# Causal triangle on GpSimd, a mask product in two maxima units, projections spread over a batch pair, and extra broad products in the router

## The chip, the cores and the metric

The kernel runs on one core of a Trainium2 chip. The metric is the device time of one execution in microseconds; the time before is the median of three runs. A core has a matrix engine (TensorE, PE in the profile, with PEld for its weight loads), a vector engine (VectorE, DVE), an activation engine (ScalarE, ACT), a general engine (GpSimd, POOL) and a queue engine that issues transfers (SyncE, SP). They run side by side, each in the order of its own program, and meet at semaphores.

## The reference

A block of three steps on x of shape 32 x 256 x 128 in fp32:

```python
x = x + 0.5 * ffn(layernorm(x))
x = x + attention(layernorm(x))
x = x + 0.5 * ffn(layernorm(x))
```

`ffn` routes each of the 8192 tokens to one of four groups by a softmax-free router (sigmoid, top 1), mixes that group's two experts (top 2 of 2, normalised), each `silu(x W_gate) * (x W_up)` of width 256, then a down projection. `attention` has 16 heads of width 8, a scale, biases on all projections, and this mask on the scores (true is masked):

```python
idx = arange(256); blk = idx // 64 * 64
qb, kb = blk[:, None], blk[None, :]
masked = (qb >= kb) & (idx[None, :] - idx[:, None] - 2 * (kb - qb) >= 1)
```

So a query sees all keys of later 64-token blocks, none of earlier ones, and inside its own block the keys up to its own place.

## The kernel before

The program has five stages on every engine: `router`, `sort(0)`, `ffn(0)`, `attention`, `sort(1)` and `ffn(1)` (the second router's logits are made inside attention).

In `router`, TensorE takes groups of four tiles of 128 tokens: it waits for the load of x, transposes the four tiles (line 1182), and multiplies the transposes of the group before by the router weights, 12 columns a tile (line 1190). ScalarE copies both results out (lines 655, 658) and, in groups 12 and 14, casts the expert weights to a high half (lines 662, 665), from which GpSimd makes the low half (line 527). VectorE makes layer-norm statistics meanwhile and scales the logits at the end (line 869). GpSimd writes the constants first: two identities, then iotas and masks, among them `mask_qk` (fp32, queries on partitions, added by VectorE) and `mask_kq` (bf16, keys on partitions, four copies side by side, added by TensorE).

`sort` and `ffn` group tokens by expert group in slots of 128, fetch rows by indirect transfers, and run gate, up, transposes and down on TensorE.

`attention` runs over 32 batches, two to a pair, in one order that is written out by hand for each engine. `b` is the batch, `n` its pair, `u` which of the two, `r` which of the two sets of stacks. Per pair TensorE transposes the normalised rows (`xn_transposes`, line 1285), then makes Q, K (`project`, line 1290) and V (`project_v`, line 1295), all through one PSUM bank, bank A. `use_xnT`, `use_q`, `use_k`, `use_v` and `use_nm` say as which use of that bank each comes. ScalarE evacuates each (`evac_*`), GpSimd splits Q and K into three bf16 parts (`split`, lines 576 to 582, a cast and a subtraction twice) and places V (`place_v`), SP sends the parts to DRAM (`write_parts`) and reads them back as stacks (`read_stack`). GpSimd also adds the output bias to the rows (line 598).

For each batch there are twelve units of maxima, three for each group of four heads. TensorE multiplies into one of three banks (`unit_max`, lines 1315 and 1320); VectorE adds the mask and takes the maximum of each head in one custom instruction, followed by a read of its accumulator (`maxima`, line 1065). Unit k = 2 of a group is the diagonal unit of the second half of the queries: four heads of 128x128. The negated maxima go through TensorE (line 1304), ScalarE and SP into the stacks of Q two batches ahead.

Then come the twelve units of scores (`unit_scores`). TensorE first writes the mask into the bank, identity times `mask_kq` (line 1330, 256 columns, for k < 2; line 1338, 512 columns, for k = 2) and adds the products to it. ScalarE takes the exponential into `prob1` or `prob0` (`exps`, line 761), which counts `st_free`. `weigh_values` (lines 1358 and 1361) waits for the third exponential of its group and multiplies by V into bank PV. It stands one group later in TensorE's order: group 0 after the scores of group 1, and so on; group 2 after the scores of group 3, and group 3 at the start of the next batch's iteration, straight behind it. `prob1` and `prob0` hold two groups.

In an iteration with u = 1 TensorE makes V of the next pair at the start and transposes, Q and K for three pairs ahead behind groups 0, 1 and 2; the iteration with u = 0 makes none. VectorE normalises the four tiles for that (`norm_pair`, line 1052) first in the same iteration. PE and VectorE write the iterations out one by one; SP, GpSimd and ScalarE run the middle of them in a hardware loop.

Of the kernel before, what the change touches and what calls it, by code (L numbers as in the profile page):

```python
# [21 lines left out]
P = 128  # L22
# [4 lines left out]
BLK = 64  # L27
# [31 lines left out]
def macaron(nc, x, wq, bq, wk, bk, wv, bv, wo, bo, attn_scale, macro_w, micro_w, gate_w, up_w, down_w, out,  # L59
            row_dram, x1_dram, part_dram):  # L60
    with ExitStack() as ctx:
# [15 lines left out]
        mask_kq = sb("mask_kq", [P, 4 * P], BF16)  # L77
# [24 lines left out]
        part_no = sb("part_no", [P, 1])  # L102
# [66 lines left out]
        const_done = sem("const_done")  # L169
        stacks_ready = sem("stacks_ready")  # L170
# [63 lines left out]
        st_free = sem("probs_ready")  # L234
        pv_done = sem("pv_done")
# [45 lines left out]

        def first(n):
            return isinstance(n, int) and n == 0

        def use_xnT(n):
            return 4 * n if isinstance(n, int) and n < 3 else 6 * n - 4

        def use_q(n):
            return use_xnT(n) + 1

        def use_k(n):
            return use_xnT(n) + 2

        def last(n):
            return isinstance(n, int) and n == PAIRS - 1

        def use_v(n):
            if first(n):
                return 3
            return 6 * n + 4 if last(n) else 6 * n + 7  # L300

        def use_nm(n, u):
            if first(n):
                return (7, 11)[u]
            if isinstance(n, int) and n >= PAIRS - 2:
                return 6 * n + 6 + 2 * u - 3 * (n - PAIRS + 2)
            return 6 * n + 6 + 5 * u
# [13 lines left out]
        def stages(i, v):  # L321
# [14 lines left out]
        def attention_loop(eng, iteration):  # L336

            for v in range(4):
                iteration(0, v)
            with eng.Fori(1, BATCH // 4 - 2) as i:  # L340
                for v in range(4):
                    iteration(i, v)
            for i in range(BATCH // 4 - 2, BATCH // 4):
                for v in range(4):
                    iteration(i, v)
            for v in range(2):
                iteration(BATCH // 4, v)
# [41 lines left out]
        def _(sp):  # L389
# [12 lines left out]
            def store_rows(r):  # L402
                sp.wait_ge(rt_rows, r + 1)
                table = row_dram[r].rearrange("(t p) c -> p t c" if r else "(p t) c -> p t c", p=P)
                for c in range(8):
                    sp.dma_start(table[:, 8 * c:8 * c + 8, :], rows[:, 8 * c:8 * c + 8, :]).then_inc(rows_out, 16)
# [35 lines left out]
            def attention():  # L442
                all_scattered(0)
                for c in range(8):
                    sp.dma_start(rows[:, 8 * c:8 * c + 8, 0:XROW],
                                 x1_tiles[:, 8 * c:8 * c + 8, :]).then_inc(x1_in[c], 16)
# [26 lines left out]
                attention_loop(sp, iteration)  # L473
# [8 lines left out]
        def _(pool):  # L482
# [19 lines left out]
            step(g.tensor_copy(part_no[:, :], pos_i[:, 0:1]))  # L502
# [11 lines left out]
            for m, sign, open_, shut in ((mask_qk, 1, (slice(0, BLK), slice(BLK, P)), (slice(BLK, P), slice(0, BLK))),  # L514
                                         (mask_kq, -1, (slice(BLK, P), slice(0, BLK)), (slice(0, BLK), slice(BLK, P)))):
                step(g.memset(m[:, :], 0.0))
                step(g.affine_select(out=m[:, 0:P], in_=m[:, 0:P], compare_op=ALU.is_ge, fill=BIG, base=0,
                                     pattern=[[-sign, P]], channel_multiplier=sign))
                step(g.memset(m[open_[0], open_[1]], 0.0))
                step(g.memset(m[shut[0], shut[1]], BIG))  # L520
            for k in range(1, 4):
                step(g.tensor_copy(mask_kq[:, k * P:(k + 1) * P], mask_kq[:, 0:P]))
# [26 lines left out]
            def ffn(r):  # L549
# [16 lines left out]
                pool.wait_ge(rows_out, 16 * 8 * (r + 1))  # L566
# [6 lines left out]
            def split(src, part, n, c, part_sem):  # L573

                c -= 6
                g.tensor_copy(part[:, 0, :], src[:, :]).then_inc(split_step, 1)  # L576
                pool.wait_ge(split_step, 6 * n + c + 1)
                g.tensor_tensor(rest[:, :], src[:, :], part[:, 0, :], ALU.subtract).then_inc(split_step, 1)
                wait_apart(pool, split_step, 6 * n + c + 2)
                g.tensor_copy(part[:, 1, :], rest[:, :]).then_inc(split_step, 1)  # L580
                pool.wait_ge(split_step, 6 * n + c + 3)
                g.tensor_tensor(part[:, 2, :], rest[:, :], part[:, 1, :], ALU.subtract).then_inc(part_sem, 1)

            def place_v(n):

                wait_apart(pool, a_free, use_v(n) + 1)
                if not first(n):
                    wait_apart(pool, pv_done, 8 * n)
# [6 lines left out]
            def pair(n, out_before, r_before):  # L595
# [4 lines left out]
                if out_before is None:  # L600
                    return
                pool.wait_ge(part_out[r_before], out_before)
                wait_apart(pool, a_free, use_q(n) + 1)
                split(qf, q_part, n, 0, q_split)
                pool.wait_ge(q_split, n + 1)
                wait_apart(pool, a_free, use_k(n) + 1)
                split(kf, k_part, n, 3, k_split)
# [12 lines left out]
            def attention():  # L620
                constant_rows()
                pool.wait_ge(w_in, 16 * N_WEIGHTS)
                pair(0, None, 0)
                pair(1, 32, 0)
                place_v(0)
                pair(2, 32, 1)

                def iteration(i, v):
                    b, n, u, r, has = stages(i, v)
                    if has["vcopy"]:  # L630
                        place_v(n)
                    if has["a"]:
                        pair(n + 3, 32 * (i + 1 + 1), r)

                attention_loop(pool, iteration)
# [9 lines left out]
        def _(act):  # L645
# [21 lines left out]
            def sort(r):  # L667
# [3 lines left out]
                def numbers(i, w):  # L671
# [3 lines left out]
                    s_.mul(slot_num[:, mine, 0, :], slot_hot[:, mine, :], part_no[:, 0:1]).then_inc(inv_part, 1)  # L675
# [58 lines left out]
            def attention():  # L734
# [28 lines left out]
                def iteration(i, v):  # L763
                    b, n, u, r, has = stages(i, v)
                    if has["prev"]:
                        act.wait_ge(pv_done, 4 * b)
                        s_.copy(pv_s[:, :, :], PV[:, :].rearrange("p (a q) -> p a q", a=2)).then_inc(pv_out, 1)
                    if has["v"]:
                        evac_v(n + 1)
                    if has["main"]:  # L770
                        exps(b, 0)
                    if has["a"]:
                        evac_xnT(n + 3, 1 - r)
                    if has["main"]:
                        exps(b, 1)
                    if has["a"]:
                        evac_q(n + 3)
# [11 lines left out]
                    if has["a"]:  # L789
                        evac_k(n + 3)  # L790
# [6 lines left out]
                    if has["main"]:  # L797
# [3 lines left out]
                        exps(b, 3, (2,))  # L801

                attention_loop(act, iteration)
# [11 lines left out]
        def _(dve):  # L815
# [240 lines left out]
            def maxima(b, units):  # L1056

                for unit in units:
# [4 lines left out]
                    heads, q, keys = (range(h + 2 * k, h + 2 * k + 2), 0, SEQ) if k < 2 else (range(h, h + 4), 1, P)  # L1063
                    for j, head in enumerate(heads):
# [49 lines left out]
            def attention():  # L1114
                dve.wait_ge(x1_in[0], 16)
# [11 lines left out]
                for c in range(1, 8):  # L1127
                    dve.wait_ge(x1_in[c], 16)
# [6 lines left out]
                def iteration(i, v):  # L1135
# [3 lines left out]
                    if has["a"]:  # L1139
# [15 lines left out]
                for b in range(BATCH + 2):  # L1155
# [384 lines left out]
```

## Time and profile before

| what | value |
|---|---|
| median of 3 runs | 1092.49 us (1091.41 to 1092.67) |
| the profiled execution, its own time | 1092.43 us |
| its span, first to last instruction | 1090.7 us |
| TensorE busy (PE) | 937.3 us, 86%, 8158 instructions |
| VectorE busy | 801.2 us, 73% |
| ScalarE busy | 522.3 us, 48% |
| GpSimd busy | 475.8 us, 44% |
| chain that ended last | PE 66%, DVE 25%, issue 4%, DMA 2%, ACT 1% |

The busy shares are means over stages that have different limits. The stages follow one another: the router to about 46 us, a sort to about 95, the first expert stage to about 293, attention to about 838, a sort to about 885, the second expert stage to the end. The chain of waits is followed back from the last instruction: each piece is work that the next piece waited for.

### The profile page before, as it was taken

The numbers are of one execution on the slowest core, as the hardware profiler recorded it, in microseconds if no ns is written. First come the engines' busy times: TensorE is split into PE (matmuls) and PEld (weight loads), VectorE is DVE, ScalarE is ACT, GpSimd is POOL, SyncE is SP. The second block draws the span as 40 slices with busy tenths as digits, with TensorE's granted clock in tenths as the row PEclk, the third lists the DMA queues.
The fourth block names the chain that finished last, engine by engine and source line by source line (L and its number), as shares of the span: only waits on it lengthen the run. The fifth ranks groups of instructions, "written<-read, shape, count | busy, mean of one in ns | idle before, by whom it ended". The sixth has DMA issues, their size and how long they took to land.

```text
span 1090.7 us, 26829 instructions
## 1 busy us (share of the span) xinstructions
PE 937.3 (86%) x8158; PEld 734.4 (67%) x8222; DVE 801.2 (73%) x3881; ACT 522.3 (48%) x1089; POOL 475.8 (44%) x557
## 2 busy tenths in 40 slices
PE   7726999999646899999999999999995269999996
PEld 7614888888612666666666676766663148888885
DVE  7295777777446889888888988888854966666663
ACT  2322444444210466666666666666663234444442
POOL 2434777777643033233332223332000357767773
PEclk9999999999955799999999999999998569999998
DMA  9030111111173333433333343333300611111110
GB/s 282 1 159 23 47 46 48 47 48 47 50 200 115 98 112 102 118 105 101 95 102 116 119 118 113 105 104 109 89 4 1 159 25 48 47 43 51 47 45 18
DMA packets 70236, 90.19 MB, mean 83 GB/s; under 512 B 9148, under 2 KB 59972, under 8 KB 65120
## 3 DMA queue, kind: packets, MB, share of 16 engines
q1 hardware_dynamic: 61408, 71.46, 22.2%
q0 software_dynamic: 8704, 17.13, 5.9%
q8 instruction: 72, 1.18, 0.5%
q14 instruction: 52, 0.43, 0.1%
HBM read 58.88 MB, written 30.22 MB: 82 GB/s over the span
## 4 chain that ended last, share of the span: by engine, by line
PE 66%; DVE 25%; issue 4%; DMA 2%; ACT 1%; SPq 0%; POOL 0%; DVEq 0%; POOLq 0%; ACTq 0%
DVE bank L1065 13%; PE bank L1267 11%; PE bank L1229 6%; PE bank L1231 6%; PE bank L1230 6%; PE bank L1240 5%; PE bank L1358 4%; PE bank L1315 3%; DVE maxs L1065 3%; PE bank L1290 3%; PE bank L1334 2%; PE bank L1190 2%; DVE prob L943 2%; PE bank L1341 2%; PE bank L1361 2%
## 5 line engine op out<-in xcount | busy, mean ns | idle before, releaser
L1065 DVE CUSTOM_DVE_ANT_0 bank<-bank,mask_qk 128x256 f32<-128x256 f32 (+1 forms) x1024 | 329.7, 389 | 74.9 <-PE bank L1315 53.1
L761 ACT ACTIVATE prob<-bank 128x512 f32<-128x512 f32 x384 | 223.3, 598 | 66.9 <-PE bank L1334 49.8
L554 POOL DMA_INDIRECT prob<-token_rows,ids x136 | 138.9, 1021 | 49.0 <-issue 38.3
L689 ACT ACTIVATE ffn_space<-bank 128x512 f32<-128x512 f32 x136 | 81.6, 600 | 160.6 <-PE bank L1231 160.6
L1031 DVE SCALAR_TENSOR_TENSOR ffn_space<-ffn_space,prob,bank 128x256 f32<-128x256 f32 x272 | 117.7, 474 | 38.8 <-ACT ffn_space L689 29.8
L1267 PE MATMUL bank<-down_s,ffn_space 128*128 x1088 | 144.2, 275 | 1.0 <-DVE norm_space L1038 0.9
L1065 DVE DVE_READ_ACCUMULATOR2_ANT maxs<- 128x1 f32 x1024 | 142.3, 139 | 0.0
L1267 PEld LDWEIGHTS bank<-down_s,ffn_space 128*128 128x128 f32 x1088 | 132.2, 192 | 1.9 <-issue 1.7
L695 ACT COPY ffn_space<-bank 128x256 f32<-128x256 f32 x272 | 88.0, 375 | 73.3 <-PE bank L1240 73.3
L1315 PE MATMUL bank<-k_stack,q_stack 72*128 72x256 bf16 x512 | 98.1, 285 | 9.3 <-DMA k_stack<-qk_parts 6.5
L1334 PE MATMUL bank<-q_stack,k_stack 74*128 74x256 bf16 x512 | 99.3, 275 | 0.0
L561 POOL DMA_INDIRECT x<-norm_space,ids x68 | 68.9, 1014 | 46.1 <-DVE norm_space L1002 24.7
L561 POOL DMA_INDIRECT out<-norm_space,ids x68 | 68.9, 1013 | 42.0 <-issue 28.3
L576 POOL CAST ffn_space<-ffn_space 128x512 bf16<-128x512 f32 x30 | 18.3, 610 | 153.1 <-ACT ffn_space L706 150.3
L1038 DVE TENSOR_TENSOR norm_space<-prob,bank 128x128 f32<-128x128 f32 x136 | 39.2, 288 | 61.8 <-PE bank L1267 61.5
L598 POOL TENSOR_TENSOR rows<-rows,bo_s 128x512 f32 (+1 forms) x16 | 20.4, 1276 | 145.0 <-DVE norm_space L1052 134.8
L1240 PE MATMUL bank<-ident,ffn_space 128*128 128x128 f32 x544 | 81.6, 273 | 0.0
L1358 PE MATMUL bank<-prob,v_aug 128*32 128x256 f32 x1024 | 81.5, 390 | 0.0
L1240 PEld LDWEIGHTS bank<-ident,ffn_space 128*128 128x128 f32 x544 | 67.8, 141 | 17.9 <-issue 0.2
L1330 PE MATMUL bank<-mask_kq,identb 128*128 128x256 bf16 x256 | 71.1, 278 | 0.0
L979 DVE TENSOR_SCALAR norm_space<-prob 128x128 f32<-128x128 f32 x136 | 46.7, 344 | 29.3 <-DMA prob<-token_rows,ids 28.8
L1229 PE MATMUL bank<-gate_hi,snT_hi 128*128 x136 | 65.5, 482 | 1.1 <-DVE snT_lo L991 0.7
(187 smaller groups left out, 1952.4 us busy)
## 6 DMA issues: line engine op xcount, KB each, us to landing
q_stack<-qk_parts SPq DMA_DIRECT2D x96, 192.0 KB
k_stack<-qk_parts SPq DMA_DIRECT2D x96, 192.0 KB
qk_parts<-ffn_space SPq DMA_DIRECT2D x32, 384.0 KB, 5.9
token_rows<-rows SPq DMA_DIRECT2D x16, 528.0 KB, 6.0
rows<-x SPq DMA_DIRECT2D x8, 520.0 KB, 7.2
rows<-in_x SPq DMA_DIRECT2D x8, 512.0 KB, 7.1
prob<-token_rows,ids POOLq DMA_INDIRECT x136, 2.6
x<-norm_space,ids POOLq DMA_INDIRECT x68, 2.3
```

Of the source, the lines that this page charges most:

```text
L554: g.indirect_dma_start(slot_rows[:, u, :], None, row_dram[r][:, :], bass.IndirectOffsetOnAxis(ap=ids[:, s:s + 1], axis=0), bounds_check=TO ...
L561: g.indirect_dma_start(FFN_DST[r][:, :], bass.IndirectOffsetOnAxis(ap=ids[:, s:s + 1], axis=0), slot_out[:, u, 0:FFN_COLS[r]], None, bound ...
L695: s_.copy(hidT[:, 1 - w, cols], HT[1 - w][:, cols]).then_inc(f_hTs, 1)
L761: s_.activation(dst, src[:, :], ACT.Exp).then_inc(st_free, 1)
L1031: ins = v_.scalar_tensor_tensor(hid[:, w, h], silu[:, w, h], slot_rows[:, u, W0 + e:W0 + e + 1], UP[w][:, h], ALU.mult, ALU.mult)
L1065: ins = v_.tensor_tensor_reduce(src[:, j * keys:(j + 1) * keys], src[:, j * keys:(j + 1) * keys], mask_qk[:, 0:keys], 1.0, LEAST, ALU.add, ...
L1229: t_.matmul(dst[:, :], snT_hi[:, w, :], hi[:, col], start=True, stop=False)
L1240: ins = t_.transpose(HT[1 - w][:, c * P:(c + 1) * P], hid[:, 1 - w, c * P:(c + 1) * P], ident[:, :])
L1267: ins = t_.matmul(Y[:, 0:C], hidT[:, w, c * P:(c + 1) * P], down_s[:, bass.ds(two_before + c * P, P)], start=(c == 0), stop=(c == FCH - 1))
L1315: ins = t_.matmul(dst[:, j * SEQ:(j + 1) * SEQ], q_stack[r][0:KMAX, u, h, 0:P], k_stack[r][0:KMAX, u, h, :], start=True, stop=True)
L1334: ins = t_.matmul(both[:, j, :], k_stack[r][0:KROWS, u, h, P:SEQ], q_stack[r][0:KROWS, u, h, :], start=False, stop=(j == 1), skip_group_ch ...
L1358: t_.matmul(dst[:, 0:SEQ], v_aug[:, 2 * u + 1, h, :], prob1[:, h % 8, :], start=(k == 0), stop=False, skip_group_check=True)
```

## The change

The two 64-token blocks of each 128-token tile change places when rows are read back for attention, and again when they are stored for the second sort (`halves`); in that order the mask inside a diagonal 128x128 block is a plain triangle. The transfers that do so are split in two. `part_no` gets a second column with the swapped partition numbers for the second sort.

The masks that TensorE wrote ahead of the scores are gone. GpSimd instead sets the masked probabilities to zero after the exponential, with two affine selects of 128x512 per head group (`mask_probs`), and `weigh_values` waits for those. GpSimd's order in a pair is written out anew, with the splits cut into high and low halves between the selects.

For head groups 1 and 3, TensorE writes the mask (`mask_qkb`, bf16, 512 columns) into the bank of the diagonal unit of the maxima before the products, and VectorE takes the maxima of its four heads with one plain reduce.

In a pair, V, the transposes and Q are now made in the iteration with u = 0, and K in the one with u = 1, with ScalarE's evacuations and bank A's order to match. The hardware loops are gone on all engines.

In the router TensorE runs eight products of identity by identity of 512 columns into an unused bank at the start, and one after each group of transposes and each group of products (`keep_busy`).

```diff
+        bank_a_order = [("xnT", 0), ("q", 0), ("k", 0), ("v", 0), ("xnT", 1), ("q", 1), ("k", 1), ("nm", 0, 0),
+                        ("xnT", 2), ("q", 2), ("k", 2), ("nm", 0, 1)]
+        for n in range(PAIRS):
+            if n + 1 < PAIRS:
+                bank_a_order.append(("v", n + 1))
+            if n + 3 < PAIRS:
+                bank_a_order.append(("xnT", n + 3))
...
-                v=u == 1 and (not known(n) or n + 1 < PAIRS),
-                vcopy=u == 0 and (not known(n) or 1 <= n < PAIRS),
-                a=u == 1 and (not known(n) or n + 3 < PAIRS),
+                v=u == 0 and n + 1 < PAIRS,
+                xq=u == 0 and n + 3 < PAIRS,
+                k=u == 1 and n + 3 < PAIRS,
...
                 for c in range(8):
-                    sp.dma_start(rows[:, 8 * c:8 * c + 8, 0:XROW],
-                                 x1_tiles[:, 8 * c:8 * c + 8, :]).then_inc(x1_in[c], 16)
+                    for here, there in halves(1):
+                        sp.dma_start(rows[here, 8 * c:8 * c + 8, 0:XROW],
+                                     x1_tiles[there, 8 * c:8 * c + 8, :]).then_inc(x1_in[c], 16)
...
+            def mask_probs(b, g4):
+
+                h = 4 * (g4 % 2)
+                pool.wait_ge(st_free, 12 * b + 3 * g4 + 2)
+                g.affine_select(out=prob1[:, h:h + 4, P:SEQ], in_=prob1[:, h:h + 4, P:SEQ], compare_op=ALU.is_ge,
+                                fill=0.0, base=0, pattern=[[0, 4], [1, P]], channel_multiplier=-1)
+                pool.wait_ge(st_free, 12 * b + 3 * g4 + 3)
+                g.affine_select(out=prob0[:, h:h + 4, :], in_=prob0[:, h:h + 4, :], compare_op=ALU.is_ge,
+                                fill=0.0, base=0, pattern=[[0, 4], [1, P]],
+                                channel_multiplier=-1).then_inc(masked, 1)
...
+                for n in range(PAIRS):
+                    b = 2 * n
+                    ahead = n + 3 < PAIRS
+                    if n >= 1:
                         place_v(n)
+                    mask_probs(b, 0)
+                    mask_probs(b, 1)
+                    if ahead:
+                        add_bias(n + 3)
+                    mask_probs(b, 2)
+                    mask_probs(b, 3)
+                    if ahead:
+                        q_high(n + 3)
+                    mask_probs(b + 1, 0)
+                    if ahead:
+                        q_low(n + 3)
+                    mask_probs(b + 1, 1)
+                    if ahead:
+                        k_high(n + 3)
+                    mask_probs(b + 1, 2)
+                    if ahead:
+                        k_low(n + 3)
+                    mask_probs(b + 1, 3)
...
+                    if k == 2 and unit // 3 % 2:
+                        v_.tensor_reduce(maxs[:, q, heads.start:heads.stop],
+                                         src[:, :].rearrange("p (h k) -> p h k", k=keys),
+                                         AX_X, ALU.max).then_inc(max_free, 1)
+                        continue
...
+                def keep_busy(count):
+                    for _ in range(count):
+                        t_.matmul(spare[:, :].rearrange("p (k c) -> p k c", k=4), identb[:, :],
+                                  identb[:, :].unsqueeze(1).to_broadcast([P, 4, P]), start=True, stop=True)
...
+                elif g % 2:
+                    t_.matmul(dst[:, :], identb[:, :], mask_qkb[:, :], start=True, stop=False, skip_group_check=True)
...
                 if k < 2:
-                    both = dst[:, :].rearrange("p (h q) -> p h q", h=2)
-                    t_.matmul(both[:, :, P:SEQ], identb[:, :], mask_kq[:, 0:2 * P].rearrange("p (h q) -> p h q", h=2),
-                              start=True, stop=False, skip_group_check=True)
...
                 else:
-                    t_.matmul(dst[:, :], identb[:, :], mask_kq[:, :], start=True, stop=False, skip_group_check=True)
...
-                pe.wait_ge(st_free, 12 * b + 3 * g + 3)
+                pe.wait_ge(masked, 4 * b + g + 1)
...
                         if g == 1:
                             if has["main"]:
                                 if u == 0:
                                     pe.wait_ge(v_ready, n + 1)
                                 weigh_values(b, 0, u)
-                            if has["a"]:
-                                project(wq_s, use_q(n + 3), 1 - r)
+                            if has["v"]:
+                                project_v(n + 1, 1 - r)
+                            if has["k"]:
+                                project(wk_s, use_k(n + 3), 1 - r)
                         if g == 2:
-                            if has["a"]:
-                                project(wk_s, use_k(n + 3), 1 - r)
+                            if has["xq"]:
+                                xn_transposes(n + 3)
...
                             if has["prev"]:
                                 project_out(b)
+                            if has["xq"]:
+                                project(wq_s, use_q(n + 3), 1 - r)
                             if has["main"]:
                                 weigh_values(b, 2, u)
```

## Rows read from the trace of the kernel before

**Rows 1.** Chain of waits, whole span and pair: start us, us, what ran

```profile
19.49 0.94 PE bank L1182 x4
20.43 1.51 PE bank L1190 x8
41.70 1.90 ACT up_hi L665
376.09 1.09 PE bank L1295 x8
466.81 0.11 PE bank L1330
468.68 0.44 PE bank L1285 x4
472.20 1.05 PE bank L1290 x2
475.46 0.91 PE bank L1290 x2
482.32 0.19 DVE bank L1065
482.51 0.06 DVE maxs L1065
792.33 1.09 PE bank L1295 x8
```

**Rows 2.** Stretches: length, each engine's busy us (instructions), granted clock, DMA share, GB/s

```profile
465.50:495.32 29.82, 28.55 (x330) 20.56 (x333) 25.79 (x164) 19.65 (x38) 9.34 (x13) 1.00 0.37 109
6.00:45.00 39.00, 38.88 (x189) 38.49 (x190) 18.58 (x136) 15.71 (x33) 9.74 (x21) 1.00 0.57 175
```

**Rows 3.** Timeline of TensorE in the pair: start us, us, line, operation, tiles

```profile
464.67 0.61 PE L1358 MATMUL bank<-prob,v_aug 128*32 128x256 f32 x8
480.76 0.61 PE L1358 MATMUL bank<-prob,v_aug 128*32 128x256 f32 x8
```

**Rows 4.** Timeline of VectorE, same pair

```profile
479.53 0.43 DVE L1065 CUSTOM_DVE_ANT_0 bank<-bank,mask_qk 128x256 f32<-128x256 f32 x1 [2.40 <-PE bank L1315]
491.92 0.19 DVE L1075 SCALAR_TENSOR_TENSOR negmax_p<-maxs,negmax_p 128x32 bf16<-128x32 f32 x1
493.26 0.43 DVE L1065 CUSTOM_DVE_ANT_0 bank<-bank,mask_qk 128x256 f32<-128x256 f32 x1
```

**Rows 5.** Groups by line, 0 to 56 us: count, busy us, mean ns, idle before

```profile
L1182 PE MATMUL bank<-ident,rows 128*128 128x128 f32 x64 | 17.3, 429 | 0.0
L527 POOL TENSOR_TENSOR up_lo<-ffn_space,up_hi 128x512 fp32r<-128x512 f32 x4 | 5.6, 1443 | 0.0
L896 DVE TENSOR_REDUCE sig<-prob 128x128 f32<-128x512 f32 x1 | 0.7, 689 | 0.0
L517 POOL TENSOR_SCALAR_AFFINE_SELECT mask_qk<-mask_qk 128x128 f32<-128x128 f32 x1 | 0.3, 293 | 0.1
```

**Rows 6.** Groups by line in the pair, 465.5 to 495.32 us

```profile
L1285 PE MATMUL bank<-ident,norm_space 128*128 128x128 f32 x4 | 0.6, 274 | 0.0
L1052 DVE TENSOR_SCALAR norm_space<-rows,ln_rstd 128x128 f32<-128x128 f32 x4 | 1.1, 339 | 0.0
L578 POOL TENSOR_TENSOR ffn_space<-ffn_space 128x512 f32<-128x512 f32 x2 | 2.3, 1157 | 0.2
L576 POOL CAST ffn_space<-ffn_space 128x512 bf16<-128x512 f32 x2 | 1.2, 610 | 9.7 <-ACT ffn_space L706 9.4 <-POOL ffn_space L582 0.2
```

**Rows 7.** Timeline of ScalarE: the last exponential of a batch

```profile
479.31 0.60 ACT L761 ACTIVATE prob<-bank 128x512 f32<-128x512 f32 x1
```

**Rows 8.** Timeline of SP: issuing the loads of x1

```profile
295.79 11.09 SPq L445 DMA_DIRECT2D rows<-x x8
```

**Rows 9.** Timeline of TensorE at the start of the second expert stage

```profile
886.64 0.79 PE L1229 MATMUL bank<-gate_hi,snT_hi 128*128 x1 [0.44 <-issue]
889.41 0.48 PE L1229 MATMUL bank<-gate_hi,snT_hi 128*128 x1
```

More of the change, by code:

```diff
@@ L405, in store_rows @@
                 for c in range(8):
-                    sp.dma_start(table[:, 8 * c:8 * c + 8, :], rows[:, 8 * c:8 * c + 8, :]).then_inc(rows_out, 16)
+                    for here, there in halves(r):
+                        sp.dma_start(table[there, 8 * c:8 * c + 8, :],
+                                     rows[here, 8 * c:8 * c + 8, :]).then_inc(rows_out, 16)
             def all_scattered(r):
@@ L511, in _ @@
             g.memset(slot_f[:, :], 0.0).then_inc(const_done, 1)
[L514 to L522, printed above, removed]
+            step(g.memset(mask_qk[:, :], 0.0))
+            step(g.affine_select(out=mask_qk[:, 0:P], in_=mask_qk[:, 0:P], compare_op=ALU.is_ge, fill=BIG, base=0,
+                                 pattern=[[-1, P]], channel_multiplier=1))
+            for k in range(4):
+                step(g.tensor_copy(mask_qkb[:, k * P:(k + 1) * P], mask_qk[:, 0:P]))
+            pool.sem_inc(mask_ready, 1)
             for k, (raw, hi, lo) in enumerate(((gate_raw, gate_hi, gate_lo), (up_raw, up_hi, up_lo))):
@@ new lines, in q_low, with k_high, k_low @@
+            def q_low(n):
+                split_low(q_part, 6 * (n - 1), q_split)
+            def k_high(n):
+                pool.wait_ge(q_split, n + 1)
+                pool.wait_ge(a_free, use_k(n) + 1)
+                split_high(kf, k_part, 6 * (n - 1) + 3)
+            def k_low(n):
+                split_low(k_part, 6 * (n - 1) + 3, k_split)
+            def mask_probs(b, g4):
[7 more added lines that the diff above has]
+                                channel_multiplier=-1).then_inc(masked, 1)
@@ L584, in place_v @@
             def place_v(n):
-                wait_apart(pool, a_free, use_v(n) + 1)
-                if not first(n):
-                    wait_apart(pool, pv_done, 8 * n)
+                pool.wait_ge(a_free, use_v(n) + 1)
+                if n > 0:
+                    pool.wait_ge(pv_done, 8 * n)
                 src = v_plain[:, :].rearrange("p (t h d) -> p t h d", t=4, d=HD)
@@ L622, in attention @@
                 pool.wait_ge(w_in, 16 * N_WEIGHTS)
-                pair(0, None, 0)
-                pair(1, 32, 0)
-                place_v(0)
[L626 to L630, printed above, removed]
-                        place_v(n)
-                    if has["a"]:
-                        pair(n + 3, 32 * (i + 1 + 1), r)
-                attention_loop(pool, iteration)
+                add_bias(0)
+                add_bias(1)
+                q_high(1)
+                q_low(1)
+                k_high(1)
+                k_low(1)
+                place_v(0)
+                add_bias(2)
+                q_high(2)
+                q_low(2)
+                k_high(2)
+                k_low(2)
+                for n in range(PAIRS):
+                    b = 2 * n
+                    ahead = n + 3 < PAIRS
+                    if n >= 1:
+                        place_v(n)
+                    mask_probs(b, 0)
[16 more added lines that the diff above has]
+                    mask_probs(b + 1, 3)
             sort(0)
@@ L1153, in iteration @@
                         split_negmax(b + 2)
-                for b in range(BATCH + 2):
-                    iteration(b // 4, b % 4)
+                attention_loop(iteration)
             router()
@@ L1316, in unit_max @@
                                         k_stack[r][0:KMAX, u, h, :], start=True, stop=True)
+                elif g % 2:
+                    t_.matmul(dst[:, :], identb[:, :], mask_qkb[:, :], start=True, stop=False, skip_group_check=True)
+                    for j in range(4):
+                        h = 4 * g + j
+                        ins = t_.matmul(dst[:, j * P:(j + 1) * P], q_stack[r][0:KMAX, u, h, P:SEQ],
+                                        k_stack[r][0:KMAX, u, h, P:SEQ], start=False, stop=(j == 3),
+                                        skip_group_check=True)
                 else:
@@ L1483, in iteration @@
                                 project_out(b)
+                            if has["xq"]:
+                                project(wq_s, use_q(n + 3), 1 - r)
                             if has["main"]:
                                 weigh_values(b, 2, u)
-                for b in range(BATCH + 2):
-                    iteration(b // 4, b % 4)
+                attention_loop(iteration)
             router()
```

126 lines of the change are left out of this document (58 added, 68 removed).

## The prediction

> **What bounds the kernel now.** I read the page first (shares and slices), then the chain of waits for the whole span, then the stretches one by one, and last the timelines of the engines inside one repeated stretch. The two expert stages and the sorts are touched by nothing in the diff that lies on their chain; what it touches is the first router stage and the attention loop.
>
> In attention the chain returns to the V projection every two batches: first at 376.09, last at 792.33 [rows 1]. That is 416.2 us for 14 pairs, 29.73 us a pair. In one pair TensorE has records for 28.55 of 29.82 us, VectorE 25.79, ScalarE 19.65, GpSimd 9.34 [rows 2], so two engines are near the limit at once, and the two batches of a pair differ. The one that carries all projections lasts from the weigh_values at 464.67 to the one at 480.76, 16.1 us [rows 3], and its chain is TensorE almost throughout; about 0.25 us of it is waiting, so 15.85 us is work. The projections in it are V 1.09, transposes 0.44, Q 1.05, K 0.91 [rows 1], together 3.49. The other batch thus holds 12.36 us of TensorE work but lasts 13.7 us: there VectorE sets the pace. It starts unit 0 at 479.53, ends the split of the maxima at 492.11 and starts the next unit 0 at 493.26 [rows 4]: 12.6 us of nearly gapless work and a turn-around of 1.15 us through TensorE.
>
> In the router TensorE is the bound: 38.88 of 39.00 us have records [rows 2]. A group of four tiles costs 0.94 us of transposes and 1.51 us of products [rows 1], 2.45 us, sixteen times. 
> **The change part by part.** *Score masks on TensorE.* A 128x256 mask product advances TensorE by 0.11 us [rows 1]; one of 512 columns I take as twice that, 0.22. Gone per batch: 8 x 0.11 + 4 x 0.22 = 1.76 us. Added: two 512-column masks for the maxima of groups 1 and 3, 0.44 us. Net -1.32 us of TensorE per batch.
>
> *Maxima on VectorE.* A diagonal unit is four steps of 0.19 + 0.06 us [rows 1], 1.00 us. In two groups of four it becomes one reduce of 128x512; the reduce of that size in the sort took 0.69 us [rows 5]. Here it reads PSUM, so the price lies between 0.35, half of that, and 1.0, no gain; nearest is the row itself, I take 0.65 and gain 0.7 us a batch.
>
> *Projections in both batches.* V, transposes and Q move into the first batch of the pair, K into the second. TensorE's work becomes 12.36 - 1.32 + 2.58 = 13.6 us and 12.36 - 1.32 + 0.91 = 11.95 us, 25.6 a pair. On ScalarE the copies change place, not number; a copy of V or K now stands between the exponentials of groups 1 and 2 and holds the score banks back about 0.3 us a time, as Q's does today. VectorE's loop becomes 11.9 us plus the turn-around: the normalisation of four tiles, 1.1 us [rows 6], already fits into it in the first batch, giving 13.0; in the second the turn-around is some 0.2 shorter, giving 12.8.
>
> *Triangle on GpSimd.* Eight affine selects of 128x512 a batch, sixteen a pair. The trace has them only at 128x128: 0.29 us [rows 5]. Bounds: a cast of 128x512 takes 0.61 us [rows 6] and has the least work of any such row; four times 0.293 is 1.17 (no fixed part at all). I take 0.65, near the cast, because a 128x128 select is as quick as simple one-input work. GpSimd then holds 9.34 + 16 x 0.65 = 19.7 us a pair, below all the others. What matters is place: weigh_values now waits for the select. Groups 0 to 2 have a whole group of TensorE work between scores and weigh_values. Group 3 has least: its last exponential starts at 479.31 and lasts 0.60 [rows 7], a select and its signals end near 480.7, and weigh_values of group 3 starts, behind that of group 2, at 480.76 [rows 3]. So it is just hidden. In the second batch k_low stands ahead of it in GpSimd's queue: a cast 0.61 and a subtraction 1.16 [rows 6], 1.8 us with gaps. Behind k_low wait mask_probs of group 3, then weigh_values on TensorE and with it the next unit of maxima. If K's evacuation comes late this costs up to 1.0 us a pair; between 0 and 1.0 I take 0.4. q_high and q_low have a group of slack, and q_high's wait for part_out comes about 2 us after the parts of the pair before have landed.
>
> *Sum of a pair.* First batch 13.6 + 0.3 = 13.9 (TensorE), second 12.8 + 0.4 = 13.2 (VectorE), 27.1 against 29.73: -2.6, times 14 = -37 us. Outside the 14 pairs: batches 0 and 29 give 1.3 each, the two gapless stretches of maxima before the loop 0.7 each: -4. The last two batches alternate between exponentials and scores; less mask and a later weigh_values cancel. The loads of x1 become sixteen: eight take 11.09 us to issue [rows 8], 1.4 each, so the first chunk is 0 to 1.4 later, 0.7 taken and lost in the rounding. The unrolled queues of SP, ScalarE and GpSimd, the extra constants and the sixteen row stores cost nothing: they lie under loads or under the sort on VectorE.
>
> *Broad products in the router.* Eight at the start run while TensorE waits for the router weights. Two per group of four tiles cost 0.22 each at 2.4 GHz, 0.44 at 1.2. Do they raise the clock? In the second expert stage the same engine had been idle, then ran 512-column products: 0.79 us for the first at 886.64, and at 889.41 the same product takes 0.48 [rows 9]. [...] Whether one broad product after each small burst holds the level no row shows. If it holds: (0.94 + 1.51)/2 + 0.44 = 1.67 against 2.45, 0.78 x 16 = 12.5 us. Two casts of expert weights on ScalarE, 1.90 us each [rows 1], are hidden today but would hold the shorter groups back by about 1 us each: -10.5 us. VectorE's statistics and the loads end long before. Behind the router VectorE's sort follows directly, so the gain stays. If it does not hold: +0.86 x 16 = +13.8 us.
>
> Sum against the profiled execution, 1090.7 us of span and 1.7 around it, 1092.4 (the median of the three runs is 1092.5): 1092.4 - 37 - 4 - 10.5 = **1041 us**.
>
> **The rivals.**
> *The router stays at 1.2 GHz.* For it: TensorE was busy throughout that stage without a rise [rows 2, 5], and the broad products are a small part of each group. Against it: the start of the expert stage [rows 9]. Then 1092.4 - 41 + 13.8 = 1065. Here the change would not do what it says.
> *GpSimd's selects near 1.17 us.* 9.34 + 16 x 1.17 = 28.1, with gaps 28.6 a pair: 1092.4 - 16 - 4 - 10.5 = 1062. For it: two-input work of that size takes 1.16 [rows 6]. Against it: the 0.29 at a quarter of the size.
> *Selects and VectorE's normalisation block each other.* If a select in the queue must wait out the normalisation, or it the select, 1.1 us [rows 6] a pair come on top: 14 x 1.1 = 15, 1056. In the trace GpSimd's casts run beside the maxima at an even 0.61, which speaks for little. The Trainium skill, "SBUF — State Buffer", on the shared port pair, says that GpSimd and certain VectorE instructions take that pair by an exclusive lock and the loser fully blocks; by that rule this rival holds where those instructions meet, and no run here shows it yet.
> *Only TensorE's work counts.* 25.6 + 0.3 = 25.9 a pair: 1092.4 - 54 - 4 - 10.5 = 1024. Against it: VectorE's loop is 25.8 by itself, with the same two engines waiting on each other through three banks.
> *Slower: GpSimd becomes the bound.* Sixteen selects in one queue with the splits decide the pair once 9.34 + 16p exceeds 29.73, p = 1.27 us, and the kernel is slower, router gain included, from p = 1.32. At 1.44, the dearest 128x512 row of GpSimd [rows 5], a pair takes 32.4: 1092.4 + 37 - 10.5 = 1119. Against it: that row has two inputs, the select one.
>
> **How the numbers follow.** Forecast 0.50 (own range 1033 to 1052), cold router 0.20, selects near 1.17 0.12, blocking 0.05, TensorE alone 0.07, slower 0.06. The range, 1028 to 1070, takes in all but the last and most of the one before, some 0.15 left out. All but the last are faster by far more than 0.2% (about what a measurement of this kernel can tell from no change): faster 0.93, same 0.01, slower 0.06.
>
> **What would show it.** Router: transposes near 0.27 us and the logits scaled on VectorE near 36 us of the span; 429 ns again and a later sort would mean the cold router. Pairs: the V projection returning every 27 us, with 128x256 mask products gone. GpSimd: selects of 0.6 to 0.7 us, and a wait of weigh_values on them in the second batch only, under 1 us a pair. VectorE: reduces of about 0.65. A select over 1 us, or weigh_values waiting in every group, would make the prediction wrong; so would a granted clock that falls inside the loop.

## The result and the profile after

The changed kernel takes 1067.19 us (median of four runs, 1066.49 to 1070.18), the kernel before 1092.58 beside it: ratio 0.977, 95% interval 0.9752 to 0.9788. That is 25.4 us less; 51 were forecast. The profiled execution took 1067.28 us, its span 1065.5.

First the page's shares of engine time, kernel after (busy us, share of the span, instructions):

```profile
PE 906.8 (85%) x7943; PEld 686.1 (64%) x7943; DVE 801.3 (75%) x3433; ACT 508.4 (48%) x1089; POOL 632.3 (59%) x810
```

To see where the time went I took four landmarks from the chain of waits (start us, us, what). Kernel before:

```profile
46.37 1.93 DVE logits L869
...
293.60 2.11 DMA x<-norm_space,ids
...
328.69 0.62 PE bank L1315 x2
...
839.78 0.97 DVE logits L869
```

The same view, kernel after; the V projection's lines answer to [rows 1]:

```profile
9.54 0.44 PE bank L1244 x4
...
11.22 0.44 PE bank L1244 x4
...
35.36 1.51 DVE logits L919
...
283.75 2.10 DMA x<-norm_space,ids
...
322.06 0.62 PE bank L1379 x2
...
475.62 1.10 PE bank L1359 x8
...
504.55 1.10 PE bank L1359 x8
...
814.26 0.97 DVE logits L919
```

The first logits are 11.0 us earlier, and the last scatter of the first expert stage ends 9.9 earlier (295.71 to 285.85). The first unit of maxima is only 6.6 earlier: 3.2 us are lost between the scatter and it. The second logits are 25.5 earlier, so attention from its first maxima on gave 18.9. Forecast for these three stretches were -10.5, 0.7 lost, and -41. Of the missing 26 us the attention loop thus holds 22 and the loads ahead of it 2.5.

Inside the loop a pair now takes 28.92 us (388.86 to 707.03 in eleven pairs), not 27.1. One pair of the kernel after, stretch view (columns as in [rows 2]):

```profile
475.60:504.50 28.90, 27.10 (x316) 18.18 (x313) 26.10 (x137) 18.72 (x38) 19.00 (x30) 1.00 0.39 121
```

GpSimd has 19.0 us, as forecast (19.7), and is far from full. VectorE, which has four reduces for sixteen of its one-head steps, still has 26.10 us against 25.79 [rows 2]. So some of its instructions got longer. Groups by line and shape of that pair, VectorE and GpSimd (count, busy us, mean ns, idle before):

```profile
L1120 DVE CUSTOM_DVE_ANT_0 bank<-bank,mask_qk 128x256 f32<-128x256 f32 x34 | 13.5, 451 | 1.6 <-PE bank L1379 1.6
L1115 DVE TENSOR_REDUCE maxs<-bank 128x4 f32<-128x512 f32 x4 | 2.7, 682 | 0.0
L1102 DVE TENSOR_SCALAR norm_space<-rows,ln_rstd 128x128 f32<-128x128 f32 x4 | 2.6, 711 | 0.0
...
L613 POOL TENSOR_SCALAR_AFFINE_SELECT prob<-prob 128x512 f32<-128x512 f32 x8 | 5.1, 636 | 6.4 <-ACT prob L812 6.4
```

The select is priced right (636 ns). The normalisation takes 711 ns a tile where it took 339 [rows 6]. The timelines show when. VectorE after, at the turn-around at which the normalisation stands (start us, us, then line, operation, tiles):

```profile
494.10 0.68 DVE L1128 TENSOR_SCALAR negmax_p<-maxs 128x32 bf16<-128x32 f32 x1
494.81 0.53 DVE L1130 SCALAR_TENSOR_TENSOR negmax_p<-maxs,negmax_p 128x32 bf16<-128x32 f32 x1
495.26 2.61 DVE L1102 TENSOR_SCALAR norm_space<-rows,ln_rstd 128x128 f32<-128x128 f32 x4
```

GpSimd after, in the same microseconds:

```profile
493.52 0.63 POOL L613 TENSOR_SCALAR_AFFINE_SELECT prob<-prob 128x512 f32<-128x512 f32 x1
494.10 0.64 POOL L616 TENSOR_SCALAR_AFFINE_SELECT prob<-prob 128x512 f32<-128x512 f32 x1
494.69 0.61 POOL L589 CAST ffn_space<-ffn_space 128x512 bf16<-128x512 f32 x1
495.38 1.23 POOL L591 TENSOR_TENSOR ffn_space<-ffn_space 128x512 bf16<-128x512 f32 x1
496.57 0.63 POOL L613 TENSOR_SCALAR_AFFINE_SELECT prob<-prob 128x512 f32<-128x512 f32 x1
497.16 0.63 POOL L616 TENSOR_SCALAR_AFFINE_SELECT prob<-prob 128x512 f32<-128x512 f32 x1
```

VectorE's L1128 starts with a select at 494.10 and ends at 494.78, 0.04 behind the select's end. L1130 ends at 495.34, the cast at 495.30. The four normalisations end at 497.87, the last select at 497.79. One by one they take 335, 1173, 667 and 669 ns: the first starts as the cast ends, the second lasts until the subtraction (L591) is done, and the third and fourth end with the two selects, all within 0.1 us. At the pair's other turn-around GpSimd is idle from 479.98 to 481.83, and the same two instructions start at 479.93 and 480.14 and take 0.18 and 0.19. GpSimd's six instructions here are the selects of group 2, the split of K (L589, L591) and, behind that, the selects of group 3. Two things therefore end almost together: VectorE's slowed turn-around, and the selects that weigh_values waits for. Which of the two holds the pair, and why, is what the experiments were for.

### The profile page after: what moved, and what is told of

Same layout as the page of the kernel before. It is cut to its first block, busy times and chain, and to the rows that moved or that the text cites. A ratio compares the mean times of both kernels' runs of the same rounds, so it can differ in the third digit from the quotient of the medians.

```text
span 1065.5 us, 25542 instructions
## 1 busy us (share of the span) xinstructions
PE 906.8 (85%) x7943; PEld 686.1 (64%) x7943; DVE 801.3 (75%) x3433; ACT 508.4 (48%) x1089; POOL 632.3 (59%) x810
## 4 chain that ended last, share of the span: by engine, by line
PE 59%; DVE 27%; issue 5%; ACT 3%; DMA 3%; POOL 2%; SPq 0%; DVEq 0%; POOLq 0%; ACTq 0%
PE bank L1331 11%; DVE bank L1120 11%; PE bank L1293 6%; PE bank L1295 6%; PE bank L1294 6%; PE bank L1304 5%; PE bank L1423 4%; DVE norm_space L1102 3%; DVE maxs L1120 2%; DVE prob L993 2%; PE bank L1407 2%; PE bank L1402 2%; PE bank L1354 2%; PE bank L1379 2%; ACT prob L812 2%
## 5 line engine op out<-in xcount | busy, mean ns | idle before, releaser
L1120 DVE CUSTOM_DVE_ANT_0 bank<-bank,mask_qk 128x256 f32<-128x256 f32 (+1 forms) x768 | 265.1, 410 | 55.8 <-PE bank L1379 40.9
L812 ACT ACTIVATE prob<-bank 128x512 f32<-128x512 f32 x384 | 218.3, 600 | 50.0 <-PE bank L1402 49.2
L613 POOL TENSOR_SCALAR_AFFINE_SELECT prob<-prob 128x512 f32<-128x512 f32 x128 | 81.5, 637 | 128.9 <-ACT prob L812 128.9
L1120 DVE DVE_READ_ACCUMULATOR2_ANT maxs<- 128x1 f32 x768 | 106.7, 139 | 0.0
L616 POOL TENSOR_SCALAR_AFFINE_SELECT prob<-prob 128x512 f32<-128x512 f32 x128 | 81.6, 637 | 1.8 <-ACT prob L812 0.4
L1379 PEld LDWEIGHTS bank<-k_stack,q_stack 72*128 72x128 bf16 x512 | 45.1, 100 | 34.2 <-DVE maxs L1120 16.2
```

The source lines that it names most:

```text
L812: s_.activation(dst, src[:, :], ACT.Exp).then_inc(st_free, 1)
L1120: ins = v_.tensor_tensor_reduce(src[:, j * keys:(j + 1) * keys], src[:, j * keys:(j + 1) * keys], mask_qk[:, 0:keys], 1.0, LEAST, ALU.add, ...
L1379: ins = t_.matmul(dst[:, j * SEQ:(j + 1) * SEQ], q_stack[r][0:KMAX, u, h, 0:P], k_stack[r][0:KMAX, u, h, :], start=True, stop=True)
```

## The experiments

All runs are compared with the kernel before on the same chip. Each edit is made to the kernel after unless said otherwise.

**1. The router alone.** The kernel before with nothing but the broad products.

```diff
...
                 pe.wait_ge(ident_ready, 1)
+                keep_busy(8)
                 pe.wait_ge(wr_in, 16 * 2)
...
                         ins.then_inc(r_xnT, 1)
+                    keep_busy(1)
...
                         ins.then_inc(r_log, 1)
+                        keep_busy(1)
```

> The kernel before with the broad products of the router alone. The profile of the changed kernel has the logits scaled 11.0 us earlier. If nothing gives that back later, 1092.5 - 11 = 1081.5 us; if a faster router only moves the wait to the sort or the first expert stage, 1087 to 1093.

1083.43 us, ratio 0.9904 (0.9879 to 0.993). In the trace the loop is left as it was (V projection at 454.81 and 484.64, 29.83 us) and its last V projection comes 10.7 us earlier (781.66 for 792.33); the span ends 8.8 earlier, the rest being lost behind the loop, which I did not follow up. The router's step stands.

**2. The selects' work without their wait, and no selects.** Theory P: VectorE's small instructions are stretched by what GpSimd runs beside them. Theory W: TensorE's wait for the selects is what costs. In the first kernel the selects run as often and as long, but on a constant; weigh_values waits for ScalarE. In the second they are gone. Both leave the triangle out of the result.

```diff
-                g.affine_select(out=prob1[:, h:h + 4, P:SEQ], in_=prob1[:, h:h + 4, P:SEQ], compare_op=ALU.is_ge,
+                g.affine_select(out=aside[:, 0, :, :], in_=still, compare_op=ALU.is_ge,
...
-                pe.wait_ge(masked, 4 * b + g + 1)
+                pe.wait_ge(st_free, 12 * b + 3 * g + 3)
```

> The changed kernel, but the affine selects read a constant and write an unused buffer, and weigh_values waits for the exponentials as before; so the triangle is left out of the result. GpSimd is as busy as in the changed kernel, but nobody waits for it. Theory P (GpSimd's instructions hold up VectorE's small ones, the split of the maxima and the normalisation, at the turn-around of the pair): a pair stays at 28.5 to 29 us, 1060 to 1068 us in all. Theory W (TensorE waits for the selects): a pair falls to 27.1 to 27.5, 1043 to 1049 us.

> The changed kernel without the affine selects, weigh_values waits for the exponentials; the triangle is left out of the result. GpSimd keeps the splits only. Theory P: the normalisation falls from 2.6 us to between 1.1 and 2.0 because the splits stay, a pair takes 27.2 to 28.2, 1043 to 1057 us. Theory W: the same as e2, 27.1 to 27.5. If neither holds and VectorE's loop is simply that long, 28.7 and 1064 us.

Selects aside: 1077.68 us, 0.9838 (0.9795 to 0.9882), slower than the kernel after and in neither of the expected ranges, so only the length of a pair can decide here. No selects: 1047.92, 0.9574 (0.9544 to 0.9604). The chain of waits of the kernel with selects aside:

```profile
421.98 2.01 PE bank L1361 x8
451.83 1.10 PE bank L1361 x8
480.75 1.10 PE bank L1361 x8
```

and its normalisation in that pair, groups by line:

```profile
L1104 DVE TENSOR_SCALAR norm_space<-rows,ln_rstd 128x128 f32<-128x128 f32 x4 | 2.6, 710 | 0.0
```

A pair at full clock takes 28.92 us, as with the real selects, although no one waits for them; the normalisation stays at 710 ns. So W alone is not it and P holds the pair by itself. The extra time of this run is another thing: the V projection takes 2.01 us at 421.98, TensorE's lower level (more below). Without selects the pair is 27.43 us (443.26, 470.69, 498.13), which fits both theories, and the normalisation 525 ns on the mean of 410 to 700 us: K's split is still beside it.

**3. The normalisation elsewhere.** Once on ScalarE, once on VectorE half a pair earlier, at the turn-around where GpSimd is idle.

```diff
-                    if has["xq"]:
-                        norm_pair(n + 3)
+                    if b == 0:
+                        norm_pair(3)
+                    if u == 1 and n + 4 < PAIRS:
+                        norm_pair(n + 4)
```

> The changed kernel with the normalisation of the four tiles inside the loop moved from VectorE to ScalarE, which waits there for TensorE at the start of a batch. The computation is complete. Theory P: the 2.5 us of the normalisation leave VectorE's loop, of which about 1 us was hidden by the turn-around, a pair falls by 1.3 to 1.7 us over 13 pairs, 1045 to 1050 us. Theory W: a pair stays at 28.9, 1064 to 1068 us.

> The changed kernel with VectorE's normalisation half a pair earlier, at the other turn-around, where GpSimd waits for work in the trace. The computation is complete and the work of each engine is the same. Theory P (GpSimd holds up VectorE's small instructions): the normalisation falls from 711 ns an instruction to 300 to 400, the pair to 27.9 as with the normalisation on ScalarE, 1053 to 1058 us. Theory L (VectorE's loop is too long by its own work): the pair stays near 28.9, 1064 to 1068 us.

On ScalarE: 1056.11 us, 0.9656 (0.9632 to 0.968), pair 27.96. Half a pair earlier: 1055.49, 0.9662 (0.9646 to 0.9678), pair 27.97, normalisation 341 ns again. Two ways to take the same thing out of the collision agree to 0.01 us, so 0.95 us a pair is what the normalisation cost there. But it gives less than its 1.5 us of stretching, and less than the 1.3 to 1.7 expected of the first of these runs, since something else is next. The chain of waits of the kernel with the early normalisation:

```profile
458.58 0.70 ACT ffn_space L763
459.40 0.62 POOL ffn_space L582
460.09 1.16 POOL ffn_space L584
...
462.43 0.57 POOL ffn_space L589
463.07 1.16 POOL ffn_space L591
464.23 0.59 POOL prob L613
464.81 0.60 POOL prob L616
465.45 0.64 PE bank L1425 x8
```

This is the queue of the prediction: K's projection, its evacuation, both halves of K's split with the selects between, and then weigh_values (L1425), 8 us without a gap.

**4. K's split behind the last selects.** With the early normalisation, and then alone.

```diff
                     mask_probs(b + 1, 2)
+                    mask_probs(b + 1, 3)
                     if ahead:
                         k_low(n + 3)
-                    mask_probs(b + 1, 3)
```

> As the kernel with the early normalisation, and GpSimd's k_low stands behind the last selects of the pair instead of ahead of them. The computation is complete. If the chain from K's projection over the splits to weigh_values of group 3 is what is left, as the trace with the normalisation on ScalarE shows, a pair falls to 27.0 to 27.5, 1043 to 1051 us. If k_low only moves the wait to place_v and group 0 of the next pair, 27.9 and 1055 us.

> The kernel after with one line moved: in GpSimd's queue the split of K comes behind the selects of group 3, the normalisation stays where it is. If VectorE's slowed turn-around alone sets the pair (our theory), the pair stays at 28.9 us, within 0.3, and the time at 1063 to 1068 us; the normalisation of four tiles stays near 700 ns a tile. If the wait of the last selects behind K's split is a cost of its own (the term of 0 to 1.0 us in the forecast), the pair falls to 28.3 or less and the time to 1058 or less, and the gain of the two moves simply adds.

Both moves: 1048.74 us, 0.9588 (0.9571 to 0.9606), pair 27.34. The split alone: 1048.76, 0.9587 (0.9571 to 0.9603), pair 27.45 (385.78 to 687.69 in eleven pairs). My theory by then, that the slowed turn-around has a place of its own and the queue is only what comes next, fell: the one line does the work of both moves. The normalisation had stayed in its place, and I expected it at 700 ns; it is at 403 on the mean of 400 to 700 us. GpSimd in the kernel with the split alone moved, at the same turn-around as above (timeline; in brackets the idle time before and what ended it):

```profile
459.07 0.64 POOL L616 TENSOR_SCALAR_AFFINE_SELECT prob<-prob 128x512 f32<-128x512 f32 x1
460.60 0.64 POOL L613 TENSOR_SCALAR_AFFINE_SELECT prob<-prob 128x512 f32<-128x512 f32 x1 [0.89 <-ACT prob L812]
461.34 0.64 POOL L616 TENSOR_SCALAR_AFFINE_SELECT prob<-prob 128x512 f32<-128x512 f32 x1
461.92 0.61 POOL L589 CAST ffn_space<-ffn_space 128x512 bf16<-128x512 f32 x1
```

VectorE there:

```profile
459.06 0.68 DVE L1128 TENSOR_SCALAR negmax_p<-maxs 128x32 bf16<-128x32 f32 x1
459.77 0.19 DVE L1130 SCALAR_TENSOR_TENSOR negmax_p<-maxs,negmax_p 128x32 bf16<-128x32 f32 x1
459.88 1.43 DVE L1102 TENSOR_SCALAR norm_space<-rows,ln_rstd 128x128 f32<-128x128 f32 x4
```

With the split gone, the selects of group 3 must wait for their exponential (0.89 us), and in this gap L1130 takes 0.19 us again, and most of the normalisation runs there too: 1.43 us for the four, where it was 2.61. L1128, beside a select, is still stretched: it ends at 459.74 and the select at 459.71. Nine of the eleven turn-arounds with a normalisation in 400 to 700 us look like this; in the other two L1130 is the stretched one. So K's split ahead of the last selects is one cause that cost twice, at the same time: it kept the last selects back (limit 27.97 us a pair, experiment 3), and it kept GpSimd running through VectorE's turn-around (limit 28.92, experiment 2). The waits of TensorE between 400 and 700 us say the same. Kernel after (total us, times, longest):

```profile
PE bank L1382 <- DVE maxs L1120: 7.1, 10, 0.7
PE bank L1368 <- DVE negmax_p L1130: 4.7, 9, 0.5
PE bank L1423 <- POOL prob L616: 2.6, 10, 0.6
```

and with the split last:

```profile
PE bank L1407 <- ACT prob L812: 1.8, 11, 0.2
PE bank L1368 <- DVE negmax_p L1130: 1.6, 9, 0.2
```

The waits for the maxima and for the selects are gone, and in the pair at 440.58 TensorE has records for 26.79 of 27.40 us: it is the bound now, or nearly so.

**5. VectorE's own mask back.** The reduces and the masks for them undone.

```diff
-                    if k == 2 and unit // 3 % 2:
-                        v_.tensor_reduce(maxs[:, q, heads.start:heads.stop],
...
-                        continue
...
-                elif g % 2:
-                    t_.matmul(dst[:, :], identb[:, :], mask_qkb[:, :], start=True, stop=False, skip_group_check=True)
...
```

> The changed kernel with VectorE's own mask and maximum in all diagonal units, as before the change, and without TensorE's mask products for them. The computation is complete. If VectorE's loop sets the pair, four units of 0.56 us become 1.0 again, the pair grows by 1.2 to 1.8 us, 1082 to 1092 us. If TensorE sets it, 0.9 us of mask products go, 1054 to 1060 us.

1086.79 us, 0.9927 (0.9901 to 0.9952). Undisturbed pairs take 29.50 us (511.54, 541.04), 0.58 more than with the reduce. VectorE then has 27.34 us a pair, 1.24 more: the gain of 0.7 us a batch was about right. The pair grows by only half of that. One thing that makes up for it is that the collision shifts: the first small instruction, L1128 in the kernel after, takes 190 ns here on the mean of 410 to 700 us, for 380. The rest of the time goes, at least in part, with stretches at the lower clock: V projections of 1.74 to 2.00 us, for 1.10. So the time lies in the range expected for a pair 1.2 to 1.8 us longer, but not for that reason: that agreement is chance.

**6. The swap of blocks at the first store.** The rows are swapped where they are stored before the loop, so that x1 comes in eight transfers of 128 partitions and not in sixteen of 64.

```diff
+                    if r == 0:
+                        there = bass.AP(tensor=row_dram[0].tensor, offset=(NT + 8 * c) * ROW,
+                                        ap=[[2 * NT * ROW, BLK], [-NT * ROW, 2], [1, 8 * ROW]])
...
-                    for here, there in halves(1):
+                    for here, there in halves(0):
                         sp.dma_start(rows[here, 8 * c:8 * c + 8, 0:XROW],
```

> The changed kernel, but the blocks change places when the rows are stored for the first sort (each partition goes to its neighbour's place in the table, with the partition numbers to match), so that x1 is loaded with eight transfers over 128 partitions again. The computation is complete. If the halved transfers held back the start of attention, the loads run near 290 GB/s again instead of 205, the first unit of maxima comes 3 to 5 us earlier, 1062 to 1064 us. If that time was hidden, 1067 us.

1063.22 us, 0.9731 (0.9714 to 0.9747), 4 us less than the kernel after; the pair stays at 28.92. The queue of SP after, which answers to [rows 8]:

```profile
285.93 16.83 SPq L453 DMA_DIRECT2D rows<-x  x16
```

Bandwidth by slices of 285 to 312 us, kernel after (GB/s):

```profile
GB/s 1 0 0 32 213 257 220 187 222 193 214 191 211 193 212 196 211 196 207 198 206 197 207 205 202 201 202 206 200 205 197 213 192 212 201 313 343 335 89 0
```

and 283 to 305 us with the swap at the store:

```profile
GB/s 0 0 1 0 9 82 236 336 334 329 298 291 294 296 295 294 297 294 294 295 292 295 296 297 293 296 291 297 291 301 290 218 14 0 140 290 277 8 0 78
```

About 205 GB/s while the half transfers run, 295 with whole ones. A whole transfer reaches twice the partitions and also carries twice the bytes (520 KB for 260); which of the two matters, no run here separates. From the end of the scatter to the first maxima it is 32.3 us (284.57 to 316.91) instead of 36.2.

**7. The three moves together.**

> Normalisation half a pair earlier, K's split behind the last selects, and the block swap done where the rows are first stored, so that x1 comes in eight whole transfers. If the three costs are separate, the 4 us of the swap come off the time of the two moves: 1043 to 1046 us, pair 27.3. If the earlier loads only shift the wait (the first batch then waits for something else), 1048 to 1050.

1043.48 us (1042.29 to 1045.39), 0.9535 (0.9518 to 0.9552): the costs were separate; the move of the swap gives 5.3 us on top of the other two (1048.74), and 4.0 by itself. It is the fastest kernel of the study, 23.7 us below the kernel after. One pair of it, stretch view:

```profile
465.82:493.16 27.34, 26.72 (x313) 18.34 (x313) 24.48 (x137) 18.54 (x38) 18.97 (x30) 1.00 0.40 118
```

## Why the prediction was right and wrong

The direction and the range held; the time was 26 us above the forecast, and the gain half of what was forecast.

- *Router, -10.5 us:* right. Transposes take 283 ns on the mean, a group 1.67 us, and the logits are scaled at 35.36 us; experiment 1 shows it alone. The cold-router rival (0.20), which gave nearly the measured time, 1065, has no part in it: that agreement is chance.
- *Price of the select, 0.65 us:* right (0.636). GpSimd is no bound, and the rivals at 1.17 us and above fall.
- *Reduce for four steps, 0.65 us:* right, 0.68 in the groups and 0.54 on the chain.
- *The term for K's split, "between 0 and 1.0 I take 0.4":* as a wait it was sized about right. With the normalisation out of the way the queue holds the pair at 27.97 us, and with the split behind the selects it is 27.34 (experiments 3 and 4): 0.63 at most. But its price was bounded by the wait of weigh_values alone. The same place in the queue also stretches VectorE, and so one line of order is worth 28.92 - 27.45 = 1.47 us a pair and 18.4 us of the whole (experiment 4), of the 22 that were missing in the loop.
- *VectorE's loop, with the normalisation, "1.1 us, already fits into it", at 13.0 us:* this is the step that failed. VectorE's instructions were taken at their old durations, while GpSimd now runs beside them. VectorE goes from one unit 0 to the next in 12.96 us in one half of the pair and in 15.97 in the other (481.90 to 497.87), where 12.8 to 13.2 were forecast. The normalisation is stretched by 4 x (711 - 339) = 1.5 us, and the two instructions ahead of it by 0.5 and 0.34, 2.3 in all. It is this that holds the pair at 28.92 us for 27.1: in experiment 2 no one waits for the selects, and the pair is as long.
- *The rival of selects and normalisation blocking each other, 0.05 at 1056:* the mechanism was there and was given far too little. I spoke against it from GpSimd's even durations beside the maxima; that holds still, since the maxima read PSUM and are not touched (451 ns), and it says nothing of instructions that read SBUF only. Its price was too low as well: 1.1 us for 2.3, because it counted the normalisation and not the two instructions ahead of it. The Trainium skill, "SBUF — State Buffer", on the shared port pair, has an exclusive lock for the whole instruction; the ends that agree to 0.08 us fit that.
- *Loads of x1, "0 to 1.4 later, 0.7 taken":* mis-sized. I counted issue time and took the bandwidth as given. Scatter to first maxima went from 33.0 to 36.2 us, 3.2 lost, and whole transfers bring them back.
- *TensorE's work, 25.6 us a pair:* too low. Where nothing else holds the pair, it has 26.7 to 26.8 us of records and the pair 27.3 to 27.4, close to the forecast pair of 27.1 though not by its sum, which let VectorE set the second batch. Of the 1.1 us some 0.34 is the way of counting, as the same terms give 15.85 + 12.36 = 28.21 us for the pair before, which has 28.55 of records [rows 2]; where the rest sits I did not take apart.

## What to carry to other kernels

When work is moved to GpSimd, draw up what runs on it in the microseconds in which VectorE does small SBUF-to-SBUF instructions on the critical path: the price of the moved work by itself says little. Cure the order of the queue first: an urgent instruction must not stand behind one that has half a period to spare, and one such place can cost on two engines. And a "limit" that an experiment lifts by half its size has a second limit beneath; look for a cause that feeds both.

## What the runs showed of the hardware that I had not expected

- Three of VectorE's SBUF-to-SBUF instructions last until GpSimd's own ends: from 0.18 to 0.68 us for 32 elements a partition (L1128), from 0.19 to 0.53 (L1130), from 339 to 711 ns (L1102). The maxima out of PSUM stay at 451 ns, and GpSimd's selects at 0.64.
- Transfers to 64 partitions ran at 205 GB/s, to 128 at 295. The Trainium skill, "SBUF — State Buffer", section "Door 1: The DMA port swizzle", lets partitions 0 to 63 reach only half of the ports; the loss here is three tenths, for transfers that are also half as large.
- The granted clock fell inside the loop in experiments 2 and 5: means of 0.96 and 0.98 in 410 to 700 us, with V projections of up to 2.01 us for 1.10: stretches at 1.2 GHz in an engine that runs at 2.4 GHz there otherwise. The kernel after shows none in that stretch (mean 1.00), though its first V projection in the loop, at 359.28, takes 2.01 us as well. It makes the totals of these two runs dearer than their edits; the single pairs at full clock are what I compared. The cause stays open.
